# First attention: longer distances between the steps of a tile, and sixteen squarings moved from ScalarE to VectorE

## The chip, the cores and the metric

The kernel runs on one core of a Trainium2 chip. The core has TensorE (PE, matrix products into PSUM), VectorE (DVE), ScalarE (ACT), GpSimd (POOL) and the DMA queues, each with its own instruction stream; they meet through semaphores. The metric is the device time of one execution in microseconds. Below, a "span" is the time from the first to the last instruction of one profiled execution.

## The reference

A block on x of four sequences of 512 tokens and 256 features: first attention, mixture of experts, second attention, mixture of experts, each behind a layer norm and added to x. The diff touches the first attention alone:

```python
proj = layernorm(x) @ w_qkv                  # q, k, v: 16 heads of 16
q = layernorm(rope(q)); k = layernorm(rope(k))   # per head, with scale and bias
a = tril(einsum('bhnd,bhmd->bhnm', q, k) ** 4)   # causal, fourth power
out = einsum('bhnm,bhmd->bhnd', a / a.sum(-1), v)
x = x + out @ w_out
```

## The kernel before

`attention_a` is one program of five instruction streams, written by hand, fully unrolled. All streams run the same loop, `for slot in SLOTS`, and each one issues in every slot what is due there; nothing but this order and the semaphores decides when something runs. An engine never overtakes its own stream, so a wait holds all that stands behind it.

The attention proper is cut into 96 units, 24 for each of the four batches (`NU = 24`). A unit has four heads, 128 keys and up to 256 queries; `units` lists (qc, g, mt, off, w, diag). Slots 0 to 7 of a batch are the first half of the queries (two units for each of four head groups, both on the diagonal, widths 256 and 128), slots 8 to 23 the second half (four units for each group: mt 0 and 1 off the diagonal, mt 2 and 3 on it, the last 128 wide). In slot s the engines do for a unit:

- PE: `score(s)` (line 453) into one of two PSUM buffers, then `weigh(s - 3)` (line 468), the product with the values. `score(u)` waits until unit u-2 was squared.
- ACT: `square(s)` (line 284), the first squaring, PSUM to `s2`; then `fourth(s - 1)` (line 292), the second squaring, if `by_act` says so.
- POOL: `causal(s)` (line 247), the mask of a diagonal unit.
- DVE: `fourth(s)` (line 602) of all other units. `s2` and `pr` have three buffers each.

After the last unit of a head group come `take_sum` (ACT, line 299), `turn_out` (PE, line 477) and `normalise` (DVE, lines 612 and 614) at 4 and 5 slots behind.

In the same slots the next batch is prepared, in tiles of 128 tokens (16 in all). `tile_at[t]` is the slot where tile t begins, and the AT_ constants say how many slots later each step comes: NORM `standardise` (DVE, line 546), TURN `turn_x` (PE, line 387), X `transposed_x` (ACT, line 306), PROJECT `project_qk` and `project_v` (PE, lines 398 and 406), ROTATE `rotate` (DVE, lines 558 and 559) and `values` (ACT, line 314), ADD `add_rotated` (POOL, line 253), CENTRE `centre` (DVE, lines 567 and 569), SQUARE `squares` (ACT, line 320), VAR `variance` (DVE, lines 577 and 578), STD `deviation` (ACT, line 325), DIVIDE `divide` (DVE, lines 585 to 590), QKT `turn_qk` (PE, line 416), READ `scale_and_bias` (ACT, lines 333 and 336), which writes qT and kT. The first unit of each half of the queries waits for READ of the tiles that it needs.

A finished tile of the output goes through `turn_z` (PE, line 428) and `transposed_z` (ACT, line 347) at slot `out_at[m]`, and two slots later through `project_out` (PE, line 439) and `add_out` (DVE, line 619). One PSUM bank holds in turn the projected q and k (`p_qk`), their transposes and the output product (`p_y`); another holds `p_xT`, `p_v` and `p_zT`. Whoever writes next waits until the one before was read: this is where waits of PE named "issue" come from, since PE's sequencer waits there for several semaphores at once.

Between two steps with a distance of one slot, an engine has only its own work of that slot as slack.

## Time and profile before

| | before |
|---|---|
| median of 3 runs | 1498.09 us (1497.14 to 1498.48) |
| profiled execution, its own time | 1499.99 us |
| its span | 1497.9 us |
| PE busy | 1061.3 us (71%) |
| DVE busy | 741.4 us (49%) |
| ACT busy | 533.9 us (36%) |
| POOL busy | 432.9 us (29%) |
| mean granted clock of TensorE | 0.781 of 2.4 GHz |

The busy times are over all five stages of the program. The first attention is the first 405.6 us. Times in the rows are counted from the start of the span; L with a number is a line of the kernel. "Granted clock" is the share of full speed at which TensorE was let run: 1.00 is 2.4 GHz, 0.50 is 1.2 GHz. Busy times of PE are durations of matmuls that overlap at their ends, so the distance between two starts is the better measure of what a matmul group costs.

### The profile page before, as it was taken

The page shows a single profiled execution, that of the slowest core. Times are in us where ns is not written, and L with a number is a line of the kernel's source. Part 1 is how long each engine was busy: PE and PEld are TensorE (multiplying, and loading weights), DVE is VectorE, ACT ScalarE, POOL GpSimd, SP SyncE. Part 2 cuts the span into 40 slices and gives each one's busy share as a digit, 9 for nine tenths or more (in the row PEclk, how much of TensorE's full clock was granted, in tenths as well). Part 3 has the DMA queues.
Part 4 walks back from the last instruction along what each step waited for, and adds up shares of the span by engine and source line. Part 5 has one row for each costly group of instructions (what it writes and reads, how often), then busy time and mean ns, then how long its engine had stood idle before and what let it go on. Part 6 is the DMA issues. An engine that isn't in the chain of part 4 may idle for free. (4 is left out here: it accounts for less than half of the span.)

```text
span 1497.9 us, 23596 instructions
## 1 busy us (share of the span) xinstructions
PE 1061.3 (71%) x6812; PEld 714.8 (48%) x6812; DVE 741.4 (49%) x2162; ACT 533.9 (36%) x991; POOL 432.9 (29%) x475
## 2 busy tenths in 40 slices
PE   5688788889750649999046886969875316599970
PEld 2344444444350328888024463635534303488860
DVE  5536455352248425555667154372724473255546
ACT  2345353354330004454031643616343300255530
POOL 1212112120106725666140110102000177165650
PEclk9667785575655769999578898989977557799985
DMA  8000000000022434443500000000003035344427
GB/s 326 1 1 1 1 1 0 1 1 1 29 93 86 171 128 144 145 150 102 224 29 1 4 1 3 2 3 0 0 4 121 17 120 185 103 146 145 151 67 273
DMA packets 64593, 111.57 MB, mean 74 GB/s; under 512 B 13059, under 2 KB 51155, under 8 KB 63965
## 3 DMA queue, kind: packets, MB, share of 16 engines
q1 hardware_dynamic: 49128, 76.14, 15.2%
q0 software_dynamic: 15360, 34.13, 6.5%
q8 instruction: 54, 0.88, 0.2%
q14 instruction: 51, 0.41, 0.1%
HBM read 64.91 MB, written 53.68 MB: 79 GB/s over the span
## 5 line engine op out<-in xcount | busy, mean ns | idle before, releaser
L453 PE MATMUL ps<-qT_a_sb,kT_a_sb 32*128 32x256 f32 (+1 forms) x768 | 136.8, 492 | 7.8 <-ACT kT_a_sb L336 7.1
L284 ACT ACTIVATE s_a_sb<-ps 128x1024 f32<-128x1024 f32 x96 | 84.7, 882 | 160.2 <-PE ps L453 160.2
L602 DVE TENSOR_TENSOR pr_a_sb<-s_a_sb 128x1024 f32<-128x1024 f32 x64 | 67.3, 1052 | 139.2 <-POOL s_a_sb L247 135.9
L247 POOL TENSOR_SCALAR_AFFINE_SELECT s_a_sb<-s_a_sb 128x512 f32<-128x512 f32 x64 | 47.0, 735 | 299.6 <-ACT s_a_sb L284 299.6
L1423 POOL DMA_INDIRECT results<-rows_mix_b_sb,toi_mix_b_sb x96 | 94.7, 986 | 89.4 <-ACT rows_mix_b_sb L1370 69.8
L1423 POOL DMA_INDIRECT results<-rows_mix_a_sb,toi_mix_a_sb x96 | 94.1, 981 | 89.1 <-ACT rows_mix_a_sb L1370 69.5
L453 PEld LDWEIGHTS ps<-qT_a_sb,kT_a_sb 32*128 32x128 f32 x768 | 85.3, 257 | 56.8 <-issue 40.4
L914 ACT ACTIVATE pr_b_sb<-ps 128x1024 f32<-128x1024 f32 x96 | 84.1, 881 | 63.5 <-PE ps L1034 50.9
L1133 DVE TENSOR_REDUCE nm_b_sb<-ps 128x2 f32<-128x256 f32 (+3 forms) x128 | 94.1, 811 | 1.1 <-PE ps L1009 1.1
L1323 PE MATMUL ps<-Wgu_sb,xT_mix_b_sb 128*128 x384 | 92.6, 385 | 0.0
L1323 PE MATMUL ps<-Wgu_sb,xT_mix_a_sb 128*128 x384 | 92.0, 383 | 0.0
L1031 PE MATMUL ps<-st_b_sb 99*128 99x256 bf16 (+1 forms) x384 | 69.8, 277 | 21.6 <-DMA st_b_sb<-maxima 10.8
L833 POOL TENSOR_TENSOR qk_b_sb<-qk_b_sb,stk_b_sb 128x512 f32<-128x512 f32 x16 | 18.6, 1162 | 222.3 <-ACT stk_b_sb L885 222.3
L1480 POOL DMA_INDIRECT dispatched<-rows_mix_a_sb,posi_mix_a_sb x64 | 62.5, 976 | 66.4 <-DVE posi_mix_a_sb L1675 47.2
L1480 POOL DMA_INDIRECT dispatched<-rows_mix_b_sb,posi_mix_b_sb x64 | 62.5, 977 | 66.2 <-DVE posi_mix_b_sb L1675 47.0
L1007 PE MATMUL ps<-st_b_sb 96*128 96x128 bf16 (+3 forms) x256 | 62.6, 304 | 20.3 <-DVE nm_b_sb L1133 14.1
L468 PE MATMUL ps<-pr_a_sb,Vs_a_sb 128*32 128x256 f32 (+1 forms) x768 | 73.3, 465 | 4.0 <-DVE z_a_sb L614 2.6
L1323 PEld LDWEIGHTS ps<-Wgu_sb,xT_mix_b_sb 128*128 128x128 f32 x384 | 70.3, 193 | 7.8
L1323 PEld LDWEIGHTS ps<-Wgu_sb,xT_mix_a_sb 128*128 128x128 f32 x384 | 70.2, 193 | 7.7
L1031 PEld LDWEIGHTS ps<-st_b_sb 99*128 99x128 bf16 x384 | 38.3, 105 | 50.1 <-issue 33.0
L1377 DVE TENSOR_SCALAR gu_mix_b_sb<-ps 128x512 f32<-128x512 f32 x48 | 33.2, 691 | 58.3 <-PE ps L1323 58.2
L1377 DVE TENSOR_SCALAR gu_mix_a_sb<-ps 128x512 f32<-128x512 f32 x48 | 33.2, 691 | 58.0 <-PE ps L1323 58.0
(350 smaller groups left out, 2294.2 us busy)
## 6 DMA issues: line engine op xcount, KB each, us to landing
xs_mix_a_sb<-dispatched SPq DMA_DIRECT2D x96, 132.0 KB
xs_mix_b_sb<-dispatched SPq DMA_DIRECT2D x96, 132.0 KB
Wgu_sb<-gate_up SPq DMA_DIRECT2D x1, 8448.0 KB, 27.2
dispatched<-dummy_mix_a_sb SPq DMA_DIRECT2D x33, 132.0 KB, 1.7
dispatched<-dummy_mix_b_sb SPq DMA_DIRECT2D x33, 132.0 KB, 1.7
Wd_mix_a_sb<-down SPq DMA_DIRECT2D x1, 4224.0 KB, 13.1
Wd_mix_b_sb<-down SPq DMA_DIRECT2D x1, 4224.0 KB, 12.7
xT_all_mix_a_sb<-results SPq DMA_DIRECT2D x8, 512.0 KB, 5.9
```

The source lines that it names most:

```text
L284: act.activation(s2[:, u % 3, :, 0:w], scores[u % 2][:, :, 0:w], ACT.Square).then_inc(s_read, 1)
L453: mm = pe.matmul(scores[u % 2][:, i, 0:w], kT[r:r + 32, b % 2, chunk, i % 2, mt * P:(mt + 1) * P], qT[r:r + 32, b % 2, chunk, qc * 256 + o ...
L468: mm = pe.matmul(oacc[c % 2][32 * i:32 * i + 32, off:off + w], Vs[:, b % 2, mt, 4 * g + i, :], pr[:, u % 3, i, 0:w], start=(mt == 0), stop ...
L602: v.tensor_tensor(pr[:, u % 3, :, 0:w], s, s, ALU.mult).then_inc(pD_ready, 1)
L914: act.activation(pr[:, (u - 1) % 3, :, 0:w], src, ACT.Exp).then_inc(p_ready, 1)
L1007: pe.matmul(ps[:, bank, 0:(j + 1) * P], st[0:KS, 0, h, j * P:(j + 1) * P], st[0:KS, 1, h, 0:(j + 1) * P], start=True, stop=False)
L1031: mm = pe.matmul(scores[(u - 1) % 2][:, i, 0:w], st[0:KR, 1, h, mt * P:(mt + 1) * P], st[0:KR, 0, h, qc * 256 + off:qc * 256 + off + w], s ...
L1133: v.tensor_reduce(nm[:, j, 2 * hp:2 * hp + 2], ps[:, bank:bank + 2, 0:(j + 1) * P], AX.X, ALU.max, negate=True).then_inc(m_read, 1)
L1323: mm = pe.matmul(p_gu[p % 2][:, i, :], xT[:, p % 2, i, c, :], up[i][c], start=(c == 0), stop=(c == 1))
L1377: v.tensor_scalar(gu[:, p % 2], p_gu[p % 2], CLIP, -CLIP, ALU.min, ALU.max).then_inc(t_clip, 1)
L1423: pool.indirect_dma_start(y_d, CLS(ap=toi[:, p % RING, i:i + 1], axis=0), ys[:, p % RING, i, :], None, bounds_check=NRES - 1, oob_is_err=F ...
L1480: pool.indirect_dma_start(xs_d, CLS(ap=posi[:, TJ * b + j, k:k + 1], axis=0), rows[:, TJ * b + j, :], None).then_inc(sent, 16)
```

## The change

Four things in the first attention. The steps of a tile lie further apart: a tile takes 15 slots from NORM to READ where it took 12, and `tile_at` begins three slots earlier (six, six, two and three in the prologue). The output steps lie on a regular grid of six slots and have a list of their own for the second step, `y_at`. Within a slot, `take_sum` and `normalise` come first, `scale_and_bias` comes before the other steps of tiles on ACT, and `turn_qk` before `turn_x` and the projections on PE; PE gets the waits that the new order of the shared PSUM banks needs. And `by_act` is true for mt 1 alone, so DVE squares the mt 0 units of the second half too: four units of 128 x 1024 in each batch.

```diff
@@ -184,18 +184,19 @@
         NC = 2 * HG
         last_unit = [NU * b + (2 * (c + 1) - 1 if c < HG else 2 * HG + 4 * (c - HG + 1) - 1)
                      for b in range(NB) for c in range(NC)]
-        by_act = [not units[u % NU][5] for u in range(NUNIT)]
+        by_act = [not units[u % NU][5] and units[u % NU][2] == 1 for u in range(NUNIT)]
         fourths_act = [sum(by_act[:u]) for u in range(NUNIT + 1)]
         fourths_dve = [u - fourths_act[u] for u in range(NUNIT + 1)]
         diagonals = [sum(units[v % NU][5] for v in range(u)) for u in range(NUNIT + 1)]
 
         BEHIND = 3
-        tile_at = [-16, -13, -9, -5] + [NU * b + d for b in range(1, NB) for d in (-23, -17, -11, -5)]
-        AT_NORM, AT_TURN, AT_X, AT_PROJECT, AT_ROTATE, AT_ADD, AT_CENTRE, AT_SQUARE, AT_VAR, AT_STD, AT_DIVIDE, AT_QKT, \
-            AT_READ = range(13)
-        out_at = [NU * b + d for b in range(NB) for d in ((15, 18, 30, 33) if b < NB - 1 else (15, 18, 30, 31))]
-        stats_at = [None] + [NU * (b - 1) - 5 for b in range(1, NB)]
-        SLOTS = range(tile_at[0], out_at[-1] + 4)
+        tile_at = [-22, -19, -11, -8] + [NU * b + d for b in range(1, NB) for d in (-26, -20, -14, -8)]
+        AT_NORM, AT_TURN, AT_X, AT_PROJECT, AT_ROTATE, AT_ADD, AT_CENTRE, AT_SQUARE = 0, 2, 3, 6, 7, 7, 8, 9
+        AT_VAR, AT_STD, AT_DIVIDE, AT_QKT, AT_READ = 10, 11, 12, 14, 15
+        out_at = [NU * b + d for b in range(NB) for d in ((20, 26, 32, 38) if b < NB - 1 else (20, 22, 30, 31))]
+        y_at = [NU * b + d for b in range(NB) for d in ((26, 32, 38, 44) if b < NB - 1 else (23, 25, 32, 33))]
+        stats_at = [None] + [NU * b - 32 for b in range(1, NB)]
+        SLOTS = range(tile_at[0], y_at[-1] + 1)
 
         def tiles(slot, at):
 
@@ -204,10 +205,6 @@
         def sums(slot, lag):
 
             return [c for c in range(NB * NC) if last_unit[c] + lag == slot]
-
-        def outs(slot, lag):
-
-            return [m for m in range(NT) if out_at[m] + lag == slot]
 
         def wait_fourth(eng, u):
 
@@ -349,12 +346,14 @@
             batch_std(0)
             act.wait_ge(const_in, 32)
             for slot in SLOTS:
+                for c in sums(slot, BEHIND + 1):
+                    take_sum(c)
                 if 0 <= slot < NUNIT:
                     square(slot)
                 if 0 <= slot - 1 < NUNIT and by_act[slot - 1]:
                     fourth(slot - 1)
-                for c in sums(slot, BEHIND + 1):
-                    take_sum(c)
+                for t in tiles(slot, AT_READ):
+                    scale_and_bias(t)
                 for t in tiles(slot, AT_X):
                     transposed_x(t)
                 for t in tiles(slot, AT_ROTATE):
@@ -363,9 +362,7 @@
                     squares(t)
                 for t in tiles(slot, AT_STD):
                     deviation(t)
-                for t in tiles(slot, AT_READ):
-                    scale_and_bias(t)
-                for m in outs(slot, 0):
+                for m in [m for m in range(NT) if out_at[m] == slot]:
                     transposed_z(m)
                 for b in range(1, NB):
                     if slot == stats_at[b] + 4:
@@ -381,6 +378,7 @@
             def turn_x(t):
 
                 pe.wait_ge(xn_ready, t + 1)
+                wait(pe, xT_ready, issued["xT"])
                 wait(pe, v_ready, issued["v"])
                 wait(pe, zT_ready, issued["zT"])
                 for c in range(2):
@@ -401,6 +399,8 @@
 
             def project_v(t):
 
+                wait(pe, xT_ready, issued["xT"])
+                wait(pe, v_ready, issued["v"])
                 wait(pe, zT_ready, issued["zT"])
                 for c in range(2):
                     mm = pe.matmul(p_v, xT[:, t % 2, c, :], wqkv[:, c, QK:], start=(c == 0), stop=(c == 1))
@@ -411,6 +411,7 @@
 
                 pe.wait_ge(normed, t + 1)
                 wait(pe, rot_parts, issued["qk"])
+                wait(pe, qkT_ready, issued["qkT"])
                 wait(pe, x_added, issued["y"])
                 for c in range(4):
                     mm = pe.transpose(p_qk[:, c * P:(c + 1) * P], qk[:, t % TJ, c * P:(c + 1) * P], ident)
@@ -486,6 +487,8 @@
                     weigh(slot - BEHIND)
                 for c in sums(slot, BEHIND + 2):
                     turn_out(c)
+                for t in tiles(slot, AT_QKT):
+                    turn_qk(t)
                 for t in tiles(slot, AT_TURN):
                     turn_x(t)
                 for t in tiles(slot, AT_PROJECT):
@@ -493,11 +496,9 @@
                         pe.wait_ge(w_in, 16)
                     project_qk(t)
                     project_v(t)
-                for t in tiles(slot, AT_QKT):
-                    turn_qk(t)
-                for m in outs(slot, 0):
+                for m in [m for m in range(NT) if out_at[m] == slot]:
                     turn_z(m)
-                for m in outs(slot, 2):
+                for m in [m for m in range(NT) if y_at[m] == slot]:
                     if m == 0:
                         pe.wait_ge(wo_in, 16)
                     project_out(m)
@@ -624,13 +625,13 @@
             batch_rstd(0)
             v.wait_ge(const_in, 32)
             for slot in SLOTS:
+                for c in sums(slot, BEHIND + 2):
+                    normalise(c)
                 if 0 <= slot < NUNIT and not by_act[slot]:
                     fourth(slot)
-                for c in sums(slot, BEHIND + 2):
-                    normalise(c)
                 for t in tiles(slot, AT_ROTATE):
                     rotate(t)
-                for m in outs(slot, 2):
+                for m in [m for m in range(NT) if y_at[m] == slot]:
                     add_out(m)
                 for t in tiles(slot, AT_NORM):
                     standardise(t)
```

## Rows read from the trace of the kernel before

**Rows 1.** Windows: stretch, length, busy us of each engine, granted clock, DMA.

```profile
107.00:131.00 24.00, 19.88 (x161) 10.98 (x159) 15.29 (x33) 13.74 (x22) 4.37 (x5) 1.00 0.00 1
131.00:148.00 17.00, 15.60 (x78) 8.29 (x79) 10.58 (x24) 7.71 (x17) 5.36 (x6) 0.50 0.00 1
148.00:155.00 7.00, 3.73 (x38) 2.02 (x36) 4.06 (x8) 2.17 (x4) 2.53 (x3) 0.98 0.00 0
323.00:383.00 60.00, 56.02 (x309) 29.79 (x310) 18.83 (x37) 25.50 (x39) 8.21 (x11) 0.50 0.00 1
```

**Rows 2.** Waits of TensorE, 36 to 410 us: us, times, longest.

```profile
PE ps L416 <- DVE qk_a_sb L590: 27.1, 11, 3.6
PE ps L387 <- DVE xn_a_sb L546: 7.8, 6, 3.4
PE ps L439 <- issue: 5.7, 2, 2.9
```

**Rows 3.** PE in order of time (start, us, what, idle before), 118 to 131.

```profile
118.03 1.04 PE L439 MATMUL ps<-wout_a_sb,zT_a_sb 128*128 128x256 f32 x4
119.00 1.13 PE L453 MATMUL ps<-qT_a_sb,kT_a_sb 32*128 32x256 f32 x8
...
121.69 0.42 PE L468 MATMUL ps<-pr_a_sb,Vs_a_sb 128*32 128x128 f32 x8
122.47 1.98 PE L398 MATMUL ps<-wqkv_a_sb,xT_a_sb 128*128 128x512 f32 x4 [0.36 <-ACT xT_a_sb L306]
...
125.25 0.71 PE L453 MATMUL ps<-qT_a_sb,kT_a_sb 32*128 32x128 f32 x8
125.89 0.64 PE L468 MATMUL ps<-pr_a_sb,Vs_a_sb 128*32 128x256 f32 x8
126.46 1.13 PE L453 MATMUL ps<-qT_a_sb,kT_a_sb 32*128 32x256 f32 x8
127.53 0.64 PE L468 MATMUL ps<-pr_a_sb,Vs_a_sb 128*32 128x256 f32 x8
128.10 0.44 PE L477 MATMUL ps<-const_sb,oT_a_sb 128*128 128x128 f32 x2
131.01 1.11 PE L416 MATMUL ps<-const_sb,qk_a_sb 128*128 128x128 f32 x4 [2.47 <-DVE qk_a_sb L590]
```

**Rows 4.** PE in order of time: slot 8 of two batches; the last matmul.

```profile
68.69 2.08 PE L453 MATMUL ps<-qT_a_sb,kT_a_sb 32*128 32x256 f32 x8 [1.42 <-ACT kT_a_sb L336]
...
345.80 2.08 PE L453 MATMUL ps<-qT_a_sb,kT_a_sb 32*128 32x256 f32 x8 [1.31 <-ACT kT_a_sb L336]
...
403.54 2.05 PE L439 MATMUL ps<-wout_a_sb,zT_a_sb 128*128 128x256 f32 x4 [0.61 <-DVE X_sb L619]
```

**Rows 5.** PE in order of time, at the lower clock.

```profile
29.14 3.78 PE L398 MATMUL ps<-wqkv_a_sb,xT_a_sb 128*128 128x512 f32 x4 [2.45 <-ACT xT_a_sb L306]
...
34.42 0.99 PE L416 MATMUL ps<-const_sb,qk_a_sb 128*128 128x128 f32 x4
...
141.05 2.08 PE L453 MATMUL ps<-qT_a_sb,kT_a_sb 32*128 32x256 f32 x8
143.06 0.66 PE L468 MATMUL ps<-pr_a_sb,Vs_a_sb 128*32 128x128 f32 x8
```

**Rows 6.** DVE in order of time, 152 to 155 us.

```profile
152.01 0.68 DVE L559 TENSOR_TENSOR qk_a_sb<-ps,const_sb 128x512 f32<-128x512 f32 x1
152.61 0.34 DVE L585 RECIPROCAL std_a_sb<-std_a_sb 128x32 f32<-128x32 f32 x1
...
154.57 0.69 DVE L590 TENSOR_TENSOR qk_a_sb<-qk_a_sb,std_a_sb 128x512 f32<-128x512 f32 x1
```

**Rows 7.** Lines by form: ScalarE's wide squaring (busy us, mean ns, idle before).

```profile
L292 ACT ACTIVATE pr_a_sb<-s_a_sb 128x1024 f32<-128x1024 f32 x32 | 33.7, 1053 | 0.0
```

**Rows 8.** DVE in order of time: two wide squarings on VectorE.

```profile
206.40 2.23 DVE L602 TENSOR_TENSOR pr_a_sb<-s_a_sb 128x1024 f32<-128x1024 f32 x1 [0.80 <-POOL s_a_sb L247]
...
231.99 1.22 DVE L602 TENSOR_TENSOR pr_a_sb<-s_a_sb 128x1024 f32<-128x1024 f32 x1
```

## The prediction

> **What bounds the kernel now.** The program runs five stages one after the other; the diff touches only the first attention, so only that stretch counts: from the start to 405.6 us, where its last matmul (line 439) ends [rows 4]. I read first the windows with the granted clock, then the waits of TensorE (PE), then PE's own instructions in order, and last what VectorE (DVE) did during PE's longest stops.
>
> The windows say that PE is the engine that sets the pace: it is busy 83 to 93 per cent in stretches where DVE and ScalarE (ACT) are busy 31 to 64 per cent [rows 1]. But PE has two speeds. From 107 to 131 us the granted clock is 1.00 (2.4 GHz), from 131 to 148 it is 0.50 (1.2 GHz), although PE is as busy there as before, and from 323 to 383 it stays at 0.50 with PE busy 56 of 60 us [rows 1]. The fall at 131 comes right after a stop of 2.47 us [rows 3]; the 7 us at full clock from 148 on have only 3.73 us of matmuls and end the same way [rows 1]. The rise at 148 comes with the projection of a tile (lines 398 and 406), the densest work that PE has. Stops of 0.36 us inside the fast stretch cost no clock [rows 3]. So a stop of 2.5 us and more is paid twice: itself, and then the stretch at 1.2 GHz until a projection.
>
> The stops are few and of one kind. `turn_qk` (line 416) waits 27.1 us in 11 places for DVE's `divide` (line 590), `turn_x` 7.8 us in 6, `project_out` 5.7 us in 2 of up to 2.9 us each [rows 2]. The distance between score units at slot 8 of a batch gives the period: (345.80 - 68.69)/3 = 92.4 us a batch, and from there to the end 59.8 us for the last one [rows 4].
>
> The Trainium skill has the same two levels ("TensorE: Matmul & The Clock Gate", section "What's actually happening": throttled is the default, activity releases it). By that rule alone a kernel with its stops gone runs at 2.4 GHz throughout, and the time would be that of rival E; but by it the dense 60 us from 323 on would have run at 2.4 GHz too, and the row shows that they did not [rows 1].
>
> **The change part by part.** Slots are counted within a batch of 24.
>
> (a) Distances. Seen by slot, PROJECT, ROTATE, QKT and READ of a tile of batches 1 to 3 stay where they were (-20, -19, -12, -11 before the batch). NORM goes three slots earlier, TURN and X two, CENTRE to DIVIDE one. `divide` thus leaves the slot just before `turn_qk` and has two slots; it shares its slot with the projection, which gives PE 2.78 us more to do before it needs the result (122.47 to 125.25) [rows 3]. What is late next? `rotate` (lines 558, 559) stays one slot ahead of `turn_qk`, which must not overwrite its PSUM. At the stop of 3.59 us it ended at 152.69, while `divide` ended at 155.26 [rows 6]; PE had come to it 3.6 us before. So about 1.0 us of that stop, the longest, stays. I take 0.9 us at three tiles of four, 2.7 a batch, where today 27.1/11 = 2.5 us is paid each time.
>
> (b) Out-projections. The y step before sat one slot behind a projection and waited for its rotate; now all are at slots 2, 8, 14, 20, two slots from QKT and from PROJECT. The 5.7 us go. Behind them come READ and X on ACT, one slot earlier: I price that at 0.4 us each (bounds 0 and 0.9), 1.6 a batch.
>
> (c) Slot 8 waits for `scale_and_bias` of the last tile, one slot before it, as now. Today 1.42 us at 1.2 GHz [rows 4]; at 2.4 GHz PE arrives 0.4 us sooner: 1.8 us, once a batch.
>
> (d) `normalise` and `take_sum` first in their slots: both have their inputs when the slot begins. This can only hand z and oT over earlier. I count nothing.
>
> (e) The squarings. Four units a batch, 16 in all, leave ACT at 1053 ns each [rows 7], 16.8 us less, and come to DVE at 1.22 us [rows 8], 19.5 us more; beside GpSimd's add of line 253 the same form took 2.23 us [rows 8]. ACT was no bound. DVE's busy share at full clock was 15.3 of 24 us [rows 1]; 4.9 us more per batch of 61 to 66 is 8 points. It is hidden as long as the result is there three slots later, about 7 us; the worst backlog that I find is a centre or a divide with a squaring, some 3 us. Cost 0, bounds -16.8 (if ACT were late) and +19.5.
>
> The Trainium skill speaks against it: "SBUF — State Buffer", "SBUF: two separate sides", says that a DVE instruction with two SBUF inputs and a reading GpSimd instruction exclude each other for a whole instruction. The pair 2.23 and 1.22 us agrees [rows 8]. If each of the 16 met one, that would be 16 x 1.01 = 16 us more of DVE, still off the path by the count above.
>
> (f) The prologue. Tiles 0 and 1 now go through all steps before tiles 2 and 3 are projected; `turn_qk` of tile 1 is ahead of their projections. By DVE's order the first score comes at 38 us against 36.98, and tile 2's `turn_qk` in slot 3 still stops some 3 us. Slot 4 of batch 0 comes about when it does now, so I count 0 (bounds -4 and +4); slots 4 to 8 gain 2 us.
>
> **The sum.** A batch at 2.4 GHz: 16 wide units at 1.07 + 0.57 = 1.64 us (126.46 to 128.10), 8 narrow ones at 0.64 + 0.42 = 1.06, 8 sums turned at up to 0.44, four tiles with a projection of 2.78, 0.97 for y (118.03 to 119.00), and about 1.1 for three transposes of which 0.44 for two is the nearest row [rows 3]: 26.2 + 8.5 + 3.5 + 19.4 = 57.6 us. Stops (a), (b), (c): 6.1. That is 63.7. The 1.8 us stop for kT is the longest left and may drop the clock; the next projection is two slots off, so I add 2.3 us a batch for that and for late squarings: 66. It fits the fast stretch of today: from 109 to 128.5 us slots take some 2.6 us, and 66/24 = 2.75. Three periods save 3 x (92.4 - 66) = 79 us. The last batch, from slot 8, has no projections: 16 units, six sums and six y or z steps make some 36 us at 2.4 GHz, and with the stops and the dependent end some 42 against 59.8 [rows 4]: 18. With the 2 us of the start: 99 us. From the profiled execution's 1499.99 us (span 1497.9) that is 1401; the median of the runs shown lies 1.9 lower, so 1399. Nothing behind 405.6 changes but the phase of its clock, some us either way.
>
> **The rivals.**
>
> B, the clock does not follow: the stops shrink but a remaining one (0.9 to 1.8 us) still costs the clock once a tile. Against it: stops under 1 us did no harm from 107 to 131. For it: the kT stop, and that units alone do not lift the clock [rows 1]. Then 27.1 + 7.8 + 5.7 = 40.6 us of stops [rows 2] fall to some 11, and a little clock is won: 30 to 55 us saved, 1445 to 1470, say 1457.
>
> C, DVE becomes the bound: at 2.4 GHz it would be busy over 80 per cent of each batch, in lumps. If all 19.5 us fall on the path: 1419.
>
> D, slower: fewer rises of the clock. PE's work at 1.2 GHz takes 1.89 times as long (5.28 against 2.78 us for a projection, 2.01 against 1.07 for scores [rows 3, 5]), so a batch 57.6 x 1.89 + 2 = 111 us. It decides where less than 27 per cent of a batch runs at 2.4 GHz: 1/92.4 = f/64 + (1 - f)/111. At f = 0.2 a batch takes 97 us and the kernel some 1517. Its place would be the moved `turn_x`, no longer beside the projection. Against it: the projections themselves keep their slots, and the stops that end the fast stretches are what goes.
>
> E, faster than forecast: no clock lost and all margins unused, 61 us a batch: 1375.
>
> F, the change does not do what it says: QKT and PROJECT keep their slots, so if `turn_qk` were held by rotate alone, the stop would stay at 2.5 us and nothing is won: 1495 to 1500. The end of rotate at 152.69 against 155.26 speaks against it [rows 6].
>
> **How the numbers follow.** Forecast (1380 to 1415) 0.57, C (1415 to 1430) 0.13, B 0.16, E (below 1380) 0.08, D 0.04, F 0.02. The likeliest is 1399. The range 1370 to 1452 leaves out a little of E, half of B, D and F, about 0.17. A measurement of this kernel can tell 0.2 per cent, 3 us, from no change: faster 0.94, within 0.02, slower 0.04.
>
> **What would show it.** Right: the period of slot 8 falls from 92.4 to 61 to 70 us; the waits of line 416 name line 559, not 590, and are near 1 us each; line 439's issue waits of 2.9 us are gone; the clock between 60 and 380 us is mostly 1.00; line 602 has 48 wide instructions. Wrong: a granted clock that still alternates (B), DVE busy over 85 per cent with line 468 waiting for line 602 (C), or long stretches at 0.50 with PE dense (D). The prediction is most exposed to what the clock does after stops between 1 and 2.5 us, of which the trace of before has few.

## The result, and the profile after

| | before, beside it | after |
|---|---|---|
| median of 4 runs | 1497.62 us (1496.58 to 1498.48) | 1419.84 us (1416.13 to 1435.01) |
| ratio after to before, 95% interval | | 0.950 [0.943, 0.957] |
| profiled execution, its own time | 1499.99 us | 1421.93 us |
| its span | 1497.9 us | 1419.9 us |
| mean granted clock of TensorE | 0.781 | 0.816 |

The kernel became faster by 78 us; 99 us were forecast (1399). The four times of after spread by 19 us, those of before by 2. All of the gain lies in the first attention: its last matmul ends at 325.60 + 1.10 = 326.7 us instead of 405.6, that is 78.9 us earlier, and the rest of the program takes 1093.2 us against 1092.3. In the kernel after, the lines of interest are 454 (`score`), 469 (`weigh`), 396 (`project_qk`), 417 (`turn_qk`), 440 (`project_out`), 281 (first squaring on ACT), 289 (second squaring on ACT), 603 (second squaring on DVE), 559 and 560 (`rotate`), 591 (end of `divide`), 613 and 615 (`normalise`), 264 (the square root of the next batch's variance on ACT) and 333 (`scale_and_bias`).

The waits of TensorE after, from 36 to 327 us (us in total, times, longest; to set beside [rows 2]):

```profile
PE ps L417 <- issue: 15.9, 10, 3.4
PE ps L454 <- ACT kT_a_sb L333: 5.5, 4, 1.6
PE ps L454 <- ACT s_a_sb L281: 2.8, 4, 1.3
PE ps L417 <- DVE qk_a_sb L591: 2.5, 1, 2.5
PE ps L396 <- ACT kT_a_sb L333: 2.0, 1, 2.0
PE ps L469 <- DVE z_a_sb L615: 1.8, 1, 1.8
PE ps L429 <- issue: 1.2, 2, 0.8
```

`turn_qk` waits for `divide` once instead of eleven times. Ten times it waits at its sequencer ("issue"), 1.6 us in the mean, because the bank that it overwrites was not yet read by `rotate`: in all ten places `rotate` ended 0.1 us before `turn_qk` began. The waits of `turn_x` for NORM and the two of `project_out` at its sequencer are gone from the list.

PE in order of time after: slot 8 of each batch, the longest stop of `turn_qk`, the stop on z, and the last matmul (to set beside [rows 4]):

```profile
66.34 1.13 PE L454 MATMUL ps<-qT_a_sb,kT_a_sb 32*128 32x256 f32 x8 [1.59 <-ACT kT_a_sb L333]
...
113.37 1.09 PE L417 MATMUL ps<-const_sb,qk_a_sb 128*128 128x128 f32 x4 [3.43 <-issue]
...
139.18 1.13 PE L454 MATMUL ps<-qT_a_sb,kT_a_sb 32*128 32x256 f32 x8 [1.58 <-ACT kT_a_sb L333]
...
211.07 2.07 PE L454 MATMUL ps<-qT_a_sb,kT_a_sb 32*128 32x256 f32 x8 [1.14 <-ACT kT_a_sb L333]
...
267.73 1.08 PE L469 MATMUL ps<-pr_a_sb,Vs_a_sb 128*32 128x256 f32 x8 [1.81 <-DVE z_a_sb L615]
...
276.19 2.08 PE L454 MATMUL ps<-qT_a_sb,kT_a_sb 32*128 32x256 f32 x8 [1.14 <-ACT kT_a_sb L333]
...
325.60 1.10 PE L440 MATMUL ps<-wout_a_sb,zT_a_sb 128*128 128x256 f32 x4 [0.60 <-DVE X_sb L620]
```

The periods (from slot 8 of one batch to slot 8 of the next) are 72.8, 71.9 and 65.1 us, 69.9 in the mean, against 92.4 before and 66 forecast. From the last slot 8 to the end it is 50.5 us, against 59.8 before and 42 forecast.

The windows after (stretch, length, busy us of PE, its weight loads, DVE, ACT and POOL, then the granted clock): the whole stretch with units, the three periods, the last batch, and a part of it:

```profile
38.00:327.00 289.00, 253.46 (x1873) 142.26 (x1872) 177.24 (x355) 147.91 (x261) 67.09 (x77) 0.83 0.00 1
66.00:139.00 73.00, 63.59 (x464) 35.01 (x464) 47.99 (x100) 38.62 (x73) 17.07 (x21) 0.84 0.00 1
139.00:211.00 72.00, 64.12 (x480) 36.86 (x480) 49.99 (x105) 38.27 (x71) 17.37 (x21) 0.87 0.01 1
211.00:276.00 65.00, 58.44 (x468) 33.44 (x468) 43.09 (x83) 37.31 (x66) 18.13 (x19) 0.89 0.00 1
276.00:327.00 51.00, 47.72 (x334) 26.09 (x334) 18.19 (x34) 22.00 (x33) 5.18 (x8) 0.76 0.00 1
266.00:300.00 34.00, 31.13 (x173) 16.74 (x174) 13.43 (x27) 14.04 (x22) 5.05 (x7) 0.51 0.00 1
```

The same stretch before:

```profile
38.00:405.00 367.00, 307.52 (x1866) 165.80 (x1862) 165.02 (x334) 163.37 (x275) 63.12 (x77) 0.68 0.00 1
```

There are only two levels, so a mean of 0.83 means that 2 x 0.17 = 34 per cent of the stretch, 98 us, ran at 1.2 GHz; before it was 64 per cent, 235 us. PE's busy time over the stretch fell by 307.5 - 253.5 = 54 us for the same work, and its idle time by (367 - 307.5) - (289 - 253.5) = 24 us: that is the split of the gain into clock and stops. An estimate that takes all time at the lower level for work, 1.89 times as long as at the higher one, gives 137 x (1 - 1/1.89) = 64 us for the clock; it is too high, because some of that time was idle. But 66 to 276 us still holds about 56 us at the lower level (2 x 0.16 x 73 + 2 x 0.13 x 72 + 2 x 0.11 x 65), and the last batch another 24.

Why `turn_qk` stops for 3.43 us at 113.37. First ACT after, then DVE after, each in order of time:

```profile
105.00 0.20 ACT L264 ACTIVATE rstd_a_sb<-mv_a_sb 128x4 f32<-128x4 f32 x1 [2.32 <-DVE mv_a_sb L529]
105.12 1.01 ACT L281 ACTIVATE s_a_sb<-ps 128x1024 f32<-128x1024 f32 x1
...
106.14 1.01 ACT L281 ACTIVATE s_a_sb<-ps 128x1024 f32<-128x1024 f32 x1
```

```profile
107.94 1.22 DVE L603 TENSOR_TENSOR pr_a_sb<-s_a_sb 128x1024 f32<-128x1024 f32 x1 [1.73 <-POOL s_a_sb L244]
...
110.78 0.69 DVE L591 TENSOR_TENSOR qk_a_sb<-qk_a_sb,std_a_sb 128x512 f32<-128x512 f32 x1
111.39 0.68 DVE L603 TENSOR_TENSOR pr_a_sb<-s_a_sb 128x512 f32<-128x512 f32 x1
111.99 0.68 DVE L559 TENSOR_TENSOR tmp_a_sb<-ps,const_sb 128x512 f32<-128x512 f32 x1
112.59 0.68 DVE L560 TENSOR_TENSOR qk_a_sb<-ps,const_sb 128x512 f32<-128x512 f32 x1
```

ACT waited 2.32 us for the variance of the next batch, with the first squarings of two units standing behind that wait. They came late, so the masks and DVE's squaring at 107.94 came late, and behind these stood `divide`, one more squaring, and only then `rotate`, which ends at 113.27; `turn_qk` starts at 113.37. The small wait for a 128 x 4 tensor is the head of that chain. A wait of 2.65 us for the same tensor, at 181.40, lies as far ahead of the 2.51 us stop of `turn_qk` at 189.77; the third of its kind is 0.9 us.

The wide second squarings after, by form: DVE's (L603), and those that ACT kept (L289):

```profile
L603 DVE TENSOR_TENSOR pr_a_sb<-s_a_sb 128x1024 f32<-128x1024 f32 x48 | 61.6, 1284 | 55.2 <-POOL s_a_sb L244 46.3 <-ACT s_a_sb L281 6.6 <-issue 1.7
L289 ACT ACTIVATE pr_a_sb<-s_a_sb 128x1024 f32<-128x1024 f32 x16 | 16.9, 1056 | 0.0
```

### The profile page after: what moved, and what is told of

It is laid out like the page before. It is cut to its first block and busy times, and to the rows that moved or that the text cites. A ratio compares the mean times of both kernels' runs of the same rounds, so it can differ in the third digit from the quotient of the medians.

```text
span 1419.9 us, 23627 instructions
## 1 busy us (share of the span) xinstructions
PE 1005.5 (71%) x6812; PEld 690.6 (49%) x6812; DVE 753.1 (53%) x2178; ACT 517.7 (36%) x975; POOL 436.9 (31%) x475
## 3 DMA queue, kind: packets, MB, share of 16 engines
q1 hardware_dynamic: 49128, 76.14, 16.2%
## 5 line engine op out<-in xcount | busy, mean ns | idle before, releaser
L603 DVE TENSOR_TENSOR pr_a_sb<-s_a_sb 128x1024 f32<-128x1024 f32 (+1 forms) x80 | 83.6, 1045 | 73.6 <-POOL s_a_sb L244 64.6
L1424 POOL DMA_INDIRECT results<-rows_mix_b_sb,toi_mix_b_sb x96 | 94.6, 986 | 89.5 <-ACT rows_mix_b_sb L1371 69.9
L454 PE MATMUL ps<-qT_a_sb,kT_a_sb 32*128 32x256 f32 (+1 forms) x768 | 112.5, 418 | 8.2 <-ACT kT_a_sb L333 5.5
L244 POOL TENSOR_SCALAR_AFFINE_SELECT s_a_sb<-s_a_sb 128x512 f32<-128x512 f32 x64 | 51.1, 799 | 168.7 <-ACT s_a_sb L281 168.4
L454 PEld LDWEIGHTS ps<-qT_a_sb,kT_a_sb 32*128 32x128 f32 x768 | 70.9, 215 | 51.4 <-issue 37.3
L1032 PE MATMUL ps<-st_b_sb 99*128 99x256 bf16 (+1 forms) x384 | 70.0, 278 | 22.1 <-issue 11.2
L469 PE MATMUL ps<-pr_a_sb,Vs_a_sb 128*32 128x256 f32 (+1 forms) x768 | 62.2, 400 | 1.8 <-DVE z_a_sb L615 1.8
```

The lines of the kernel that those rows point to most:

```text
L454: mm = pe.matmul(scores[u % 2][:, i, 0:w], kT[r:r + 32, b % 2, chunk, i % 2, mt * P:(mt + 1) * P], qT[r:r + 32, b % 2, chunk, qc * 256 + o ...
L469: mm = pe.matmul(oacc[c % 2][32 * i:32 * i + 32, off:off + w], Vs[:, b % 2, mt, 4 * g + i, :], pr[:, u % 3, i, 0:w], start=(mt == 0), stop ...
L603: v.tensor_tensor(pr[:, u % 3, :, 0:w], s, s, ALU.mult).then_inc(pD_ready, 1)
L1032: mm = pe.matmul(scores[(u - 1) % 2][:, i, 0:w], st[0:KR, 1, h, mt * P:(mt + 1) * P], st[0:KR, 0, h, qc * 256 + off:qc * 256 + off + w], s ...
L1424: pool.indirect_dma_start(y_d, CLS(ap=toi[:, p % RING, i:i + 1], axis=0), ys[:, p % RING, i, :], None, bounds_check=NRES - 1, oob_is_err=F ...
```

## The experiments

Theory: `divide` coming one slot too late for `turn_qk` cost the stops and, by them, the clock; the squarings are worth nothing. Rivals: the squarings are the gain; or the order within the slots; or the distance alone is enough on the old kernel too. The ratios below are to the kernel before, measured beside each run.

**1. `sq_on_act`: the changed kernel with the squarings back on ACT.**

```diff
-        by_act = [not units[u % NU][5] and units[u % NU][2] == 1 for u in range(NUNIT)]
+        by_act = [not units[u % NU][5] for u in range(NUNIT)]
```

> The changed kernel with only the squarings undone: the sixteen mt 0 squarings are back on ScalarE, all distances stay. Theory (distances and clock): VectorE gets 19.5 us of work back that was hidden, so the time stays within 8 us of 1420, and the granted clock from 38 to 327 us stays above 0.78. Rival 1 (the gain needs ScalarE relieved): 1440 or more, with ScalarE's first squaring late. Rival 2 (VectorE had become the bound): 1400 or less.

Measured: 1419.63 us (1416.94 to 1423.09), ratio 0.9458 [0.9431, 0.9485]. That is 0.2 us from after, as the theory had it. By form, DVE's wide squarings from 36 to 327 us:

```profile
L603 DVE TENSOR_TENSOR pr_a_sb<-s_a_sb 128x1024 f32<-128x1024 f32 x32 | 39.5, 1236 | 73.0 <-POOL s_a_sb L244 66.8 <-ACT s_a_sb L281 6.0
```

The sixteen squarings cost DVE 61.6 - 39.5 = 22.1 us, nothing of which can be seen at the end. In the changed kernel they are neither a gain nor a loss that these runs can tell.

**2. `only_sq`: the kernel before with the squarings on DVE, nothing else.**

```diff
-        by_act = [not units[u % NU][5] for u in range(NUNIT)]
+        by_act = [not units[u % NU][5] and units[u % NU][2] == 1 for u in range(NUNIT)]
```

> The kernel before with only the squarings moved. Theory: turn_qk still waits for divide 2.5 us and more eleven times, the clock still falls after each, so 1490 to 1505. Rival 1 (relief of ScalarE is what paid): 1460 or less. Rival 2 (VectorE more loaded makes the stops longer): over 1505.

Measured: 1484.94 us (1483.35 to 1491.29), ratio 0.9908 [0.9877, 0.9939]. Some fourteen us faster, between what the theory (1490 to 1505) and the first rival (1460 or less) had. `turn_qk` still waits for `divide` as before, in as many places and as long in total; what moved is the clock:

```profile
38.00:390.00 352.00, 291.44 (x1864) 158.05 (x1860) 183.11 (x350) 148.86 (x259) 62.98 (x77) 0.72 0.00 1
```

The mean is 0.72 against 0.68. PE's busy time fell from 307.5 to 291.4 us, its idle time stayed (60.6 us against 59.5), and nearly all of it lies in the second and third period (88.9 and 83.0 us against 92.4 and 93.0). So the squarings do bring something where the rest is unchanged, and it is no longer seen once the distances are changed. Why the clock is higher in those two periods was not found.

**3. `divide_late`: the changed kernel with DIVIDE one slot before QKT again, as in the kernel before.**

```diff
-        AT_VAR, AT_STD, AT_DIVIDE, AT_QKT, AT_READ = 10, 11, 12, 14, 15
+        AT_VAR, AT_STD, AT_DIVIDE, AT_QKT, AT_READ = 10, 11, 13, 14, 15
```

> The changed kernel with divide back in the slot just before turn_qk (AT_DIVIDE 13 for 12), all else as changed. Theory: the stops of turn_qk name divide again and grow from 1 to 3 or 4 us in three tiles of four, the clock falls after each, and a large part of the gain goes: 1460 to 1495. Rival (the other distances and the grid of the output steps carry the gain, or the clock rises anyway): 1420 to 1435, some 1.7 us for each of 12 stops and nothing more.

Measured: 1463.69 us (1459.54 to 1465.79), ratio 0.9743 [0.9719, 0.9767]. One number changed, and 44 of the 78 us are gone. In the profiled executions the first attention ends at 367.95 instead of 326.70, 41 us later; the other 3 us lie behind it. The wait is back:

```profile
PE ps L417 <- DVE qk_a_sb L591: 42.7, 11, 6.6
```

The clock is down to 0.75 over the stretch with units, where after has 0.83:

```profile
38.00:368.00 330.00, 275.41 (x1878) 153.37 (x1876) 189.00 (x357) 148.86 (x261) 59.38 (x77) 0.75 0.00 1
```

The waits of `turn_qk` grew from 15.9 + 2.5 = 18.4 to 42.7 us, by 24, and took the place of some others: PE's idle time over the stretch grew by 54.6 - 35.5 = 19 us. Its busy time grew by 275.4 - 253.5 = 22 us for the same work, and that is the clock. So these stops are paid for about twice, as the prediction had it.

**4. `rotate_first`: the changed kernel with `rotate` ahead of `normalise` and the squaring on DVE.**

```diff
             for slot in SLOTS:
+                for t in tiles(slot, AT_ROTATE):
+                    rotate(t)
                 for c in sums(slot, BEHIND + 2):
                     normalise(c)
...
-                for t in tiles(slot, AT_ROTATE):
-                    rotate(t)
```

> The changed kernel with rotate ahead of normalise and fourth in its slot on VectorE. Theory: what is left of the stops of turn_qk is the wait for rotate (10 waits, 15.9 us), which loses the 0.7 us squaring and its wait for score, square and mask, so they fall to under 6 us in all; the clock falls less often: 1395 to 1412. Rival (the stops only move to the squaring that is now behind rotate, or the clock falls for another reason): 1415 to 1425.

Measured: 1417.97 us (1404.57 to 1422.95), ratio 0.9428 [0.9369, 0.9488]; not to be told from after. The waits of `turn_qk` at its sequencer fell from 15.9 us to these:

```profile
PE ps L417 <- issue: 6.8, 4, 2.8
```

The waits came close to the theory (under 6 us), the time did not (1395 to 1412). The periods fell to 67.1, 70.3 and 61.2 us, 11.3 us less in all, and the last batch gave 8.9 of it back: it took 59.4 us. A window over most of it shows why:

```profile
254.00:308.00 54.00, 51.23 (x281) 27.29 (x282) 20.35 (x38) 22.07 (x33) 7.52 (x10) 0.50 0.00 1
```

PE is 95 per cent busy, at half clock, for 54 us. In front of it stands the same stop of 1.8 us on `normalise` as after has at 267.73. Most of what was won in the periods was lost to the clock's course in the last batch.

**5. `divide_early`: the kernel before with ADD to DIVIDE one slot earlier, nothing else.** DIVIDE comes at 9 and QKT at 11, as far apart as in after; every other step keeps its slot.

```diff
-            AT_READ = range(13)
+            AT_READ = 0, 1, 2, 3, 4, 4, 5, 6, 7, 8, 9, 11, 12
```

> The kernel before with one thing alone: ADD to DIVIDE one slot earlier each, so that divide has two slots before turn_qk (AT_ADD 4, AT_CENTRE 5, AT_SQUARE 6, AT_VAR 7, AT_STD 8, AT_DIVIDE 9; QKT stays 11). Theory: turn_qk's 27.1 us of stops on divide fall below 12, the clock falls less often, 1435 to 1470. Rival (the distances only work together with the new grid of output steps and NORM, or the stop moves to rotate at full length): 1480 or more.

Measured: 1488.65 us (1485.71 to 1491.65), ratio 0.9921 [0.9899, 0.9944]. My theory (1435 to 1470) fell and the rival held. The waits of PE from 36 to 400 us:

```profile
PE ps L387 <- DVE xn_a_sb L546: 16.0, 6, 5.4
PE ps L468 <- DVE z_a_sb L614: 10.7, 5, 2.5
PE ps L453 <- ACT kT_a_sb L336: 10.6, 5, 2.7
PE ps L428 <- issue: 8.1, 5, 3.3
PE ps L439 <- issue: 5.7, 2, 2.9
PE ps L453 <- ACT s_a_sb L284: 5.4, 4, 3.4
PE ps L416 <- issue: 5.4, 5, 1.2
```

The 27.1 us of `turn_qk` [rows 2] are 5.4 (and 2.0 on `rotate`), but `turn_x` went from 7.8 us to 16.0, `weigh` on z from 2.6 to 10.7, kT from 7.1 to 10.6 and `turn_z` (line 428) from 5.2 to 8.1; `project_out` kept its 5.7. PE's idle time from 38 us to the end of the first attention, at 395, rose by 10 us (69.3 against 59.5); its busy time fell by 20 (287.7 against 307.5), so what was gained is the clock. The stops moved to steps whose due times the old stop had covered.

**6. `early_order`: the same, and also the new order of `normalise` and `take_sum`.**

```diff
             for slot in SLOTS:
-                if 0 <= slot < NUNIT and not by_act[slot]:
-                    fourth(slot)
                 for c in sums(slot, BEHIND + 2):
                     normalise(c)
+                if 0 <= slot < NUNIT and not by_act[slot]:
+                    fourth(slot)
```

(and `take_sum` likewise ahead of the squarings on ACT)

> divide_early (the kernel before with ADD to DIVIDE one slot earlier) with the new order of normalise and take_sum in addition. Theory (several stops of 2 us and more guard the same stretches, so each repair alone brings little): the 10.7 us of waits for z go below 4, those for xn (16.0) and line 439 (5.7) stay, 1465 to 1482. Rival (the order costs or brings nothing here): 1485 to 1492.

Measured: 1486.13 us (1483.26 to 1496.74), ratio 0.9904 [0.9873, 0.9936]. The waits came as the theory had them, the time as the rival had it. The 10.7 us on z left the list, and the kernel cannot be told from `divide_early`: `turn_x` (16.3 us, longest 5.4) and `project_out` (5.7, longest 2.9) remain, and kT grew from 10.6 us to 16.2 (longest 4.6). That fits the theory that one repair is worth little while another stop stands in the same stretch; the repairs of `turn_x` and of the output steps were not tried alone.

**7. `order_undone`: the changed kernel with the old order of `normalise` and `take_sum`.**

```diff
             for slot in SLOTS:
-                for c in sums(slot, BEHIND + 2):
-                    normalise(c)
                 if 0 <= slot < NUNIT and not by_act[slot]:
                     fourth(slot)
+                for c in sums(slot, BEHIND + 2):
+                    normalise(c)
```

(and `take_sum` back behind the squarings on ACT)

> The changed kernel with only the order inside a slot undone for two steps: normalise again behind fourth on VectorE, take_sum again behind the squarings on ScalarE. The prediction counted this part at nothing. Theory now (before_lift showed a stop of 2.65 us on z at 2.4 GHz, divide_early five of up to 2.5): weigh waits for z again in the first half of each batch, 2 us and more at 2.4 GHz, the clock falls there, 1435 to 1455. Rival (the part is worth nothing, as predicted): 1415 to 1425.

Measured: 1441.22 us (1434.39 to 1455.29), ratio 0.9596 [0.9561, 0.9631]. The order that I had priced at nothing is worth some 20 us in the changed kernel (21 between the medians; its four times are 1434 to 1455, and the eight of after and `sq_on_act` are 1416 to 1423 but for one of 1435). The waits of PE, in the slowest of the four executions:

```profile
PE ps L417 <- issue: 13.7, 10, 2.8
PE ps L469 <- DVE z_a_sb L615: 12.2, 7, 4.7
```

`weigh` stands for up to 4.7 us until the result that holds its PSUM buffer was normalised, where after has one such stop of 1.8. The trace of the kernel before has two, of 1.3 us each, in its last batch (at 336.64 and 360.12, both at 1.2 GHz):

```profile
PE ps L468 <- DVE z_a_sb L614: 2.6, 2, 1.3
```

**8. `before_lift` and 9. `lift`: more work for PE, in the last batch alone.** Both kernels get four additional value projections (eight calls on a full 128 x 128 array, results not used) in slot 7 of the last batch, one in the kernel before, one in the kernel after.

```diff
+                if slot - NU * (NB - 1) in (7,):
+                    wait(pe, zT_ready, issued["zT"])
+                    for k in range(4):
+                        for c in range(2):
+                            pe.matmul(p_v, xT[:, (NT - 1) % 2, c, :], wqkv[:, c, QK:], start=(c == 0), stop=(c == 1))
```

> The kernel before with four extra copies of the value projection of the last tile (8 matmuls, result never read) in slot 7 of the last batch, where PE stops for kT anyway. It adds work and removes none. Theory (dense full-width matmuls bring the clock up, units do not): 3.8 us more work at 1.2 GHz, of which 1.3 hide in the stop, but the clock is at 1.00 from about 350 us on in place of 383: 1480 to 1490. Rival (the clock is set by how busy PE is, whatever it runs): no rise, 1500 to 1504.

> The changed kernel with the same four extra copies in slot 7 of the last batch. It adds work and removes none. Theory: the stop of 1.81 us in slot 5 of the last batch puts the clock to 0.50 for 34 us, since no projection follows; the copies end that after some 10 us: 1406 to 1415. Rival: 1420 to 1425, the copies' own 2 to 4 us.

Measured: `before_lift` 1508.26 us (1506.75 to 1512.14), ratio 1.0051 [1.0031, 1.0070]; `lift` 1415.95 us (1411.42 to 1420.59), ratio 0.9441 [0.9422, 0.9460]. PE in order of time in `before_lift`:

```profile
346.19 6.12 PE L502 MATMUL ps<-wqkv_a_sb,xT_a_sb 128*128 128x256 f32 x16
...
362.11 1.08 PE L468 MATMUL ps<-pr_a_sb,Vs_a_sb 128*32 128x256 f32 x8 [2.65 <-DVE z_a_sb L619]
```

And its windows before, between and behind these two rows:

```profile
327.00:350.00 23.00, 21.65 (x123) 12.65 (x124) 10.85 (x20) 10.03 (x19) 5.29 (x7) 0.50 0.00 1
351.00:361.00 10.00, 8.46 (x72) 5.09 (x70) 1.62 (x4) 5.94 (x9) 0.63 (x1) 1.00 0.00 0
362.00:410.00 48.00, 46.59 (x252) 22.96 (x252) 10.11 (x20) 18.43 (x25) 4.58 (x7) 0.50 0.00 1
```

The clock rose within these matmuls, where before it stayed at 0.50 until 383 [rows 1]. Ten us later a stop of 2.65 us on z took it away for at least 48 us with PE 97 per cent busy, and the kernel became some 7 us slower. The rise is as the theory had it, the time (1480 to 1490) is not. In `lift`, on the kernel after, the added matmuls and the windows:

```profile
275.14 4.75 PE L503 MATMUL ps<-wqkv_a_sb,xT_a_sb 128*128 128x256 f32 x16
...
267.00:277.00 10.00, 9.10 (x50) 5.40 (x51) 6.54 (x14) 4.89 (x9) 3.59 (x4) 0.50 0.01 2
277.00:318.00 41.00, 38.31 (x343) 22.15 (x341) 17.54 (x32) 21.65 (x32) 5.28 (x8) 1.00 0.01 1
```

The clock rose within the group here too. The stretch at the lower level after the stop on z is 10 us in this profile, the fastest of the four executions, against 34 in after. But `sq_on_act` and `rotate_stats`, which have the same stop and no added work, had 14 us, so how much of the 24 us the added work is worth is open. A gain over after in the median (3.9 us) the intervals do not show. Nor do these two runs tell whether it was the full array or the unbroken work, which also fills PE's wait for kT at slot 8, that brought the clock up.

**10. `rotate_stats`: `rotate` first, and a slot more for the batch statistics.**

```diff
-        stats_at = [None] + [NU * b - 32 for b in range(1, NB)]
+        stats_at = [None] + [NU * b - 33 for b in range(1, NB)]
...
-                    if slot == stats_at[b] + 4:
+                    if slot == stats_at[b] + 5:
                         batch_std(b)
...
-                    if slot == stats_at[b] + 5:
+                    if slot == stats_at[b] + 6:
                         batch_rstd(b)
```

(with the diff of `rotate_first`)

> rotate_stats_lift without the copies: rotate first, batch statistics with one slot more. Theory: the copies were worth some 4 us there as in lift, the two repairs some 10 to 12 together, so 1404 to 1412, and the clock is low for longer in the last batch. Rival (the copies made the difference): 1415 or more.

Measured: 1406.06 us (1395.51 to 1410.06), ratio 0.9353 [0.9309, 0.9398]. The number is in the theory's range. The waits of `turn_qk` and of `weigh`:

```profile
PE ps L417 <- issue: 6.0, 5, 1.5
...
PE ps L469 <- DVE z_a_sb L615: 1.8, 1, 1.8
```

The window over the last batch:

```profile
270.00:313.00 43.00, 40.03 (x334) 22.61 (x332) 17.71 (x33) 21.74 (x32) 5.29 (x8) 0.90 0.00 1
```

The longest stop at the sequencer falls from 2.8 us (`rotate_first`) to 1.5: the long ones came from the batch statistics, as read in the chain at 105 us. The periods are 70.6, 65.7 and 67.7 us, 5.9 us less than after in all, and the last batch takes 43.3. That last figure has the same stop of 1.8 us ahead of it as the 50.5 of after and the 59.4 of `rotate_first`; the clock merely came back sooner. So of the 14 us between the medians of this run and after, about half lies in the clock's course in the last batch. Beside `rotate_first`, which lacks only the slot for the statistics, the periods are even 5 us longer in all, and the whole gain lies in the last batch (59.4 to 43.3). That the slot for the statistics took away the long stops is shown; that this is what made the kernel faster is not.

**11. `rotate_stats_lift`: both together, with the additional projections of `lift`.**

> The changed kernel with three additions: rotate first in its slot, the batch statistics one slot earlier with a slot more between the variance, its root on ScalarE and the rest, and the four extra copies. Theory: the two stops of 2.5 and 2.8 us at slot 0 that rotate_first left come from ScalarE waiting for the batch variance and go, the last batch runs at 1.00 from about 10 us after slot 5 on: 1385 to 1402. Rival (the stops have another cause): 1403 to 1412.

Measured: 1404.68 us (1389.08 to 1405.03), ratio 0.9322 [0.9267, 0.9378]. The long stops are gone and the clock in the last batch came back after 10 us, as the theory had it, but the time lies in the rival's range (1403 to 1412), not in the theory's (1385 to 1402). Its first attention ends at 307.2 us, with a clock of 0.89 over it. It has the lowest median of this study, 15 us below after and 6.8 per cent below before; from `rotate_stats` and `best_sq_act` it cannot be told apart.

**12. `best_sq_act`: that version with the squarings back on ACT** (the diff of `sq_on_act`).

> rotate_stats_lift with the sixteen squarings back on ScalarE. Theory: with the stops of rotate and statistics gone VectorE is the engine that PE still waits for, so its 19.5 us count now: 1392 to 1402. Rival 1 (hidden as before): 1402 to 1408. Rival 2 (ScalarE, in order and waiting for VectorE's sums, is late with the first squaring): over 1408.

Measured: 1406.33 us (1398.73 to 1411.07), ratio 0.9373 [0.9329, 0.9417]. The squarings are hidden here too, as the first rival had it: 1.7 us lie within the spread of either, and the 2 to 12 us of the theory (1392 to 1402) did not come.

Not tried alone were the grid of the output steps, the greater distances of NORM, TURN and X, the moved batch statistics, and the new order of the tile steps on PE and ACT. What each of them is worth, beside the 44 us of `divide` and the 20 or so of the order, is open, and the shares need not add up.

## Why the prediction was right, and where it was off

**What bounds the kernel: right in the main.** Undoing the distance of `divide` alone brought 19 us of idle PE, 22 us of slower work and 44 us of time (`divide_late`). Two parts of the reading were too simple. "A stop of 2.5 us and more is paid twice" does not hold as a line between stops: in after, the stop of 2.51 us at 189.77 cost no clock, while the clock fell at a stop of 1.14 us (154.05) and at one of 1.81 (267.73); the trace of before had one of 2.09 us (169.18) without a fall. And "until a projection": in the last batch of after no projection follows, and the clock came back after 34 us all the same.

**(a) Distances: right in kind, in size short.** "I take 0.9 us at three tiles of four" is measured as 1.6 us in ten places: `rotate` does hold `turn_qk`, but its lateness was read from one slot in which DVE had only a narrow squaring (0.69 us) ahead of it. The chain at 105 us, from ACT's wait for the batch variance through masks and squaring to `divide` and `rotate`, was not in the working, although `stats_at` stood in the diff. `rotate_stats` took away the stops that came from it.

**(b) Out-projections: right.** The 5.7 us went. The 1.6 us a batch that I set against it (READ, X and the bank) was too much: the waits at the sequencer show 1.2 us of `turn_z` (line 429) in two places over all batches.

**(c) Slot 8: right.** Forecast 1.8 us once a batch, measured 1.59, 1.58, 1.14 and 1.14. Behind the first two the clock fell (at 69 and 140.5 us), as the 2.3 us for it had allowed.

**(d) `normalise` and `take_sum` first, "I count nothing": wrong.** It is worth some 20 us (`order_undone`). At the old pace z was ready when `weigh` came in nearly all places; the two waits of 1.3 us in the trace of before were the sign that its margin was small, and I did not read them. The zero needed a cover named, and that cover was PE's slowness. Since I took it for granted with the rest of the change, it did not spoil the sum: had the order not been part of the change, 1399 would have been too low by that much more. So the missing term did no harm by luck.

**(e) The squarings, "Cost 0": right for the changed kernel.** ACT gave back 16 x 1.056 = 16.9 us, DVE took 22.1, against 16.8 and 19.5 forecast, and the end did not move clear of noise (`sq_on_act`, `best_sq_act`). On the old kernel they bring 14 us, close to my bound of -16.8, which I had tied to ACT being late. That nearness is chance as far as is known: the 14 us came by the clock, for a reason that stays open.

Behind it, the rule on shared access to SBUF that was weighed there (the Trainium skill, "SBUF — State Buffer", section "SBUF: two separate sides"): if every moved squaring had met a GpSimd instruction, DVE would have had 35.5 us more; it had 22.1, so by this rule few of them met one, and no effect on the end can be seen.

**(f) The prologue: right.** The first score comes at 37.98 us against 38 forecast, and tile 2 stops 2.5 us against 3; one stop of 2.0 us of the projection on READ at 53.12 was not foreseen. Slot 8 comes at 66.34 instead of 68.69, 2.35 us earlier, where 2 was counted.

**The sum.** A batch was forecast at 57.6 + 6.1 + 2.3 for the clock = 66, and measured at 69.9. The term that was mis-sized is the last: 56 us at 1.2 GHz over three periods cost 56 x 0.47 = 26 us, 8.8 a batch in place of 2.3. With that the sum would be 72.5, so the other terms were together 2.6 us too high. In these, two errors stand against each other: PE's busy time in a period, less the 8.8 us of the clock, is some 53 us where 57.6 were priced, and its idle time 7.9 us where 6.1 were. The three periods saved 277.1 - 209.8 = 67.3 us, not 79. The last batch was forecast at 42 and took 50.5: 24 us of it at the lower level cost 24 x 0.47 = 11 us, and without those it would have been 39. The stop that opened it, `weigh` on z at 267.73, comes from slot 5, ahead of the stretch that I had costed. So 67.3 + 9.3 + 2.35 = 79 us, which is the gain; of the missing 20 us, 11.7 lie in the periods and 8.7 in the last batch.

**The rivals.** B (the clock does not follow, 1457) is the half-truth: some of the stops of 1.1 to 3.4 us still cost the clock, but 56 us of it over the three periods, not most of it. C (DVE the bound) and D (fewer rises) did not come; DVE is busy 43 to 50 of the 65 to 73 us of a period, and taking 22 us of work from it changed nothing (`sq_on_act`). F had the holder right and the length wrong: `rotate` does hold `turn_qk` in ten places, for 1.6 us in the mean and not 2.5. E (1375, no clock lost) was not reached by any version; with clock 0.89, the best version's profiled span of 1402.4 us still has 2 x 0.11 x 269 = 59 us at the lower level.

For rival E the Trainium skill was named ("TensorE: Matmul & The Clock Gate", section "What's actually happening": throttled by default, released by activity). Two levels and no third agree with every window that holds one level here. But PE was 95 and 97 per cent busy at 0.50 for 54 and 48 us (`rotate_first`, `before_lift`), so being busy did not release it here.

## What to carry to other kernels

Where TensorE has two clock levels, price a stop by the stretch that follows it as well, and look for what is due shortly after every stop that you remove: on a faster engine, waits appear or grow that the old trace shows small or not at all, so a "zero" must name the cover, and the cover must still be there at the new pace. Repairs of due times can depend on each other: one tried alone on the old kernel looked almost useless (0.9921 here), although undoing it in the new one costs more than half of the gain. In an in-order stream, a wait for a tiny tensor counts with everything that stands behind it, so look at the small once-a-batch steps too when a long stop is left over. And read a gain of a few us by where it lies: what `rotate_stats` gained over `rotate_first` lay in the last batch, where the moved step has no work.

## What the runs showed of the hardware that was not expected

- The length of a stop alone did not decide whether the higher clock level was lost. In after it fell at stops of 1.14 us (154.05) and 1.81 us (267.73) and stayed through one of 2.51 us (189.77); stops of 0.36 us in the kernel before did not cost it [rows 3].
- How long the lower level then lasts differs from kernel to kernel. Behind the same stop on z it lasted about 14 us in `sq_on_act` and `rotate_stats`, 34 in after and 54 in `rotate_first`, with PE 90 per cent busy or more in each and no projection in between. This may be part of the spread of the times of one kernel: 19 us in after, 15 to 18 in `rotate_first`, `rotate_stats` and `rotate_stats_lift`, against 2 to 7 us in the kernel before and 5 in `before_lift`. But `sq_on_act`, which lies nearest to after, spread by 6 us only, so that is not shown.
- In all four runs that have the added matmuls on the full array, the clock rose within the group: `before_lift` (346.19 to 352.31), `lift` (275.14 to 279.89), `rotate_stats_lift` and `best_sq_act`. In the last three the stretch behind the stop on z was 10 us, against 14 to 54 in the four without them. Whether the full array or the unbroken work did it was not tested.
